# Unread matmul products in five waits of TensorE, in a two-layer vision kernel

## The chip, the cores and the metric

The kernel runs on one core of a Trainium2 chip. The metric is the device time of one execution in microseconds (us). Engines are called as the profile calls them: PE is TensorE, PEld its weight loads, DVE is VectorE, ACT is ScalarE, POOL is GpSimd, SP is SyncE, which issues DMAs here.

## What is computed

The input x is 4 x 96 x 48 x 48, float32. Two layers are added to it one after the other, each behind a group norm (32 groups of 3 channels):

```python
# layer 0, per pixel: cosine similarity with a 13 x 13 window, top 8, softmax, weighted sum
x = x + L0(gn(x))        # enhanced = agg + layernorm(x); out = enhanced + w2 relu(w1 enhanced + b1) + b2
# layer 1: projection, 3x3 depthwise conv, four scans with 16 states, layer norm, gate,
# 1x1 conv (c1), 3x3 depthwise conv (c2), 1x1 conv (c3), squeeze-and-excite factor s
xz = in_proj(gn(x)); xi, z = split(xz)
ys = y1 + y2 + y3 + y4                       # the four scans of silu(conv(xi))
u  = layernorm(ys) * z
t  = c3(relu(bn2(c2(relu(bn1(c1(u)))))))
s  = sigmoid(se2(relu(se1(mean(t)))))
x  = x + t + t * s
```

## The kernel before

A loop runs over the 4 images of the batch (`Fori` on each engine, about 1273 us an iteration). Each engine has its own program and its own branch back to the loop's head; order between engines is by semaphores that are waited for by hand. No planner is involved: what stands in TensorE's program is run in that order, and a wait holds all that is behind it on TensorE.

In one iteration TensorE does, in this order:

- Norms of layer 0: `norm_half` (L915) makes sums of squares in two halves, then deviations from the mean in two halves, then, behind VectorE's copies and ScalarE's squares, the variances in two halves. Each half is three products of 96x384.
- Window tiles: 18 tiles of 8 x 16 pixels, pipelined over `TILES + 2` steps. Step t makes `sims(t)` (L942, L946), `aggregate(t - 2)` (L958), `turn_keys(t)` (transposes, L969), `turn_weights(t - 1)` (transposes, L979) and `turn_aggregate(t - 2)` (L986). `turn_keys(1)` waits for ScalarE's copy of the keys of tile 0 (L617), which is queued behind ScalarE's work for the layer norm.
- FFN: two planes of w1 and one of w2 (L883; a plane is six chunks of 384 columns).
- Group norm of layer 1: `channel_mean` (L903) waits for VectorE's statistics of x after layer 0, `channel_var` (L907) for VectorE's second moments; ScalarE and VectorE then make the normed input, and the in_proj planes (L883) wait for that.
- Convolution, projections, and the scans: 18 runs of 16 pieces, some 940 us, in which TensorE broadcasts rows into PSUM and adds up y.
- Layer norm of y and gate (L1161), then c1 (three planes, L883). c1's first half waits for VectorE's first gated half (L1529), its second for the second half.
- c2 as nine diagonal taps (L883), c3 (L1161), then `se1` (L1198) and `se2` (L1201), two one-column products of the squeeze factor. After them ScalarE makes the sigmoid, VectorE the output, ScalarE issues its store, and the next iteration begins: VectorE norms the next image (L1262), ScalarE squares it (L579), and L915 waits for that.

`mm` is `nc.tensor.matmul`. A float32 product is issued as two MATMUL records with a weight load each. PSUM has 8 banks; `PS[:, bank, 0:CH]` is one bank's first 384 columns.

Of the kernel before, what the change touches and what calls it, by code (L numbers as in the profile page):

```python
# [35 lines left out]
CH = ROWS * W  # L36
# [27 lines left out]
FIRST_CUBIC_AT, FIRST_LOG1P_AT, FIRST_DLT_AT, FIRST_CUMSUM_AT, FIRST_UX_AT = 10, 10, 11, 12, 14  # L64
REST_AT, REST_LO_AT, FIRST_C_AT = 2, 5, 4
CUBIC_AT, LOG1P_AT, DLT_AT, CUMSUM_AT, UX_AT = 3, 2, 3, 4, 13
LN_1E12 = 27.631021115928547
CUB_SCALE = 3 ** -0.5
LOG_MARGIN = 6e-8
# [51 lines left out]
def build(nc, x, pack, back, xpw, masks, maskq, sels, out):  # L121
# [3 lines left out]
    with ExitStack() as ctx:  # L125
# [7 lines left out]
        PK = sb("packed_weights", [128, PWIDTH])  # L133
# [13 lines left out]
        PS = ctx.enter_context(nc.psum_tensor("psum", [128, 8, 512], f32))  # L147

        def w(name, rows=128, lo=0, n=None):
            at, width = PCOL[name]  # L150
            return PK[0:rows, at + lo:at + lo + (width - lo if n is None else n)]
# [714 lines left out]
        def _(pe):  # L866
            mm = nc.tensor.matmul
            ident = w("ident")
# [18 lines left out]
            def cut(ap):  # L887
                return lambda c: ap[:, c * CH:(c + 1) * CH]
# [6 lines left out]
            def taps(pad, diag):  # L895
# [2 lines left out]
                         lambda c, k=k: v[:, c * ROWS + k // 3:c * ROWS + k // 3 + ROWS, k % 3:k % 3 + W])  # L898
                        for k in range(9)]

            def channel_mean(b, k):
                pe.wait_ge(gn_mv.sem, gn_mv.at(b, k))
                mm(PS[0:C, 7, 0:1], w("gmean", C), small(MV), start=True, stop=True).then_inc(gn_mean.sem, 1)  # L903

            def channel_var(b, k):
                pe.wait_ge(gn_vc.sem, gn_vc.at(b, k))
                mm(PS[0:C, 7, 1:2], w("gmean", C), small(VC), start=True, stop=True).then_inc(gn_var.sem, 1)  # L907
# [3 lines left out]
            with pe.Fori(0, BATCH) as b:  # L911
# [20 lines left out]
                def sims(t):  # L932

                    i, j = divmod(t, NT_X)
                    ky, kx = key_origin(i, j)
                    mask = (kind(i, NT_Y) * 3 + kind(j, NT_X)) * KEYS
                    pe.wait_ge(k_ready.sem, k_ready.at(b, t + 1))
                    if t >= 2:
                        pe.wait_ge(exp_ready.sem, exp_ready.at(b, t - 1))
                        pe.wait_ge(rest_ready.sem, rest_ready.at(b, t - 1))  # L940
                    for hf in range(2):
                        mm(PS[:, 2 * (t % 2) + hf, 0:KEYS // 2], tb("query", t, C),  # L942
                           xn_img[:, ky + 10 * hf:ky + 10 * hf + 10, kx:kx + KEY_X], start=True, stop=False,
                           skip_group_check=True)
                    for hf in range(2):
                        last = mm(PS[:, 2 * (t % 2) + hf, 0:KEYS // 2], MQ[:, :],  # L946
                                  MK[:, mask + hf * KEYS // 2:mask + (hf + 1) * KEYS // 2], start=False, stop=True,
                                  skip_group_check=True)
                    last.then_inc(s_ready.sem, 1)
# [39 lines left out]
                for t in range(TILES + 2):  # L989
                    if t < TILES:  # L990
                        sims(t)
                    if t >= 2:
                        aggregate(t - 2)
                    if t < TILES:
                        turn_keys(t)
                    if 1 <= t <= TILES:
                        turn_weights(t - 1)
                    if t >= 2:
                        turn_aggregate(t - 2)
# [7 lines left out]
                      halves=[(hid_ready, hid_ready.at(b, h + 3)) for h in range(2)])  # L1007


                channel_mean(b, 2)  # L1010
                channel_var(b, 2)
                pe.wait_ge(xg_ready.sem, xg_ready.at(b, 3))
                plane([(w("in_a", C), cut(u(FG, L, C)))], 128, xi_psum, halves=())
                plane([(w("in_b", C), cut(u(FG, L, C)))], 128, xi_psum,
# [142 lines left out]
                def half_plane(lhs_rhs, rows, bank, h, done):  # L1157

                    for c in range(3 * h, 3 * h + 3):
                        for k, (lhs, rhs) in enumerate(lhs_rhs):  # L1160
                            last = mm(PS[0:rows, bank + c % 3, 0:CH], lhs, rhs(c), start=(k == 0),  # L1161
                                      stop=(k == len(lhs_rhs) - 1))
                    last.then_inc(done.sem, 1)
# [16 lines left out]
                for h in range(2):  # L1180
                    pe.wait_ge(yvar_ln.sem, yvar_ln.at(b, h + 1))
                    half_plane([(w("z_b", C), cut(ZG[0:C, :]))], 64, 3 * h, h, z_psum)
                for k in range(3):
                    plane([(wb("c1a", 128, k * 128, 128), cut(u(YA))),
                           (wb("c1bm", 128, k * 128, 128), cut(u(YB)))], 128, c1_psum,
                          halves=[(c1_pad, c1_pad.at(b, 2 * k + h - 1)) if k else (u_ready, u_ready.at(b, 2 * h + 2))
                                  for h in range(2)])
# [4 lines left out]
                for h in range(2):  # L1192
# [7 lines left out]
                pe.wait_ge(se1_ready.sem, se1_ready.at(b))  # L1200
                mm(PS[0:C, 7, 3:4], wb("se2", E // 4), small(SE1, E // 4), start=True, stop=True)\  # L1201
                    .then_inc(se2_psum.sem, 1)


        @block.vector
        def _(dve):
# [5 lines left out]
            v.memset(small(LEAST, 128), 1e-36)  # L1212
            v.memset(small(LNC, 128), LN_1E12).then_inc(setup_v.sem, 1)
            dve.wait_ge(loaded.sem, LOADS)
# [467 lines left out]
```

## Time and profile before

| | us |
|---|---|
| median of 3 runs | 5106.96 (5103.11 to 5109.41) |
| the profiled execution | 5114.31 |
| its span (first to last instruction) | 5112.3 |
| PE busy | 3596.1 (70%) |
| DVE busy | 4408.0 (86%) |
| ACT busy | 3600.2 (70%) |
| POOL busy | 3818.2 (75%) |

Busy times are sums over the whole span. The profile also tells which share of TensorE's full clock was granted in each stretch: 1.00 is 2.4 GHz, 0.50 is 1.2 GHz, and a value between means that the stretch holds both. "Idle before" an instruction, in square brackets in a timeline, is the time that its engine stood still ahead of it, with what ended it.

### The profile page before, as it was taken

To read this page: it belongs to the slowest core of one execution; us is meant where nothing else is said; L and a number is where in the kernel's file an instruction comes from. 1 tells how busy PE (TensorE), PEld (TensorE's weight loads), DVE (VectorE), ACT (ScalarE), POOL (GpSimd) and SP (SyncE) were. 2 spreads that over 40 slices of the span, in tenths; PEclk is the share of its full clock that TensorE was granted. 3 is DMA by queue.
4 is the path that set the end of the run, shared out by engine and by line. 5 is a ranking of instruction groups with operands and counts; after the bars stand their busy time and mean duration, and the time that the engine had idled before them with its cause. 6 is when DMAs were issued, how large, how long until landed. Compare 5 with 4: busy or idle time off the path is not lost.

```text
span 5112.3 us, 52151 instructions
## 1 busy us (share of the span) xinstructions
PE 3596.1 (70%) x12340; PEld 1737.7 (34%) x12340; DVE 4408.0 (86%) x3932; ACT 3600.2 (70%) x4625; POOL 3818.2 (75%) x2252
## 2 busy tenths in 40 slices
PE   7766666669876666666987666666688766666668
PEld 5322222224532222222453222222245322222224
DVE  5699999996569999999656999999955699999995
ACT  5688888872568888886256888878625688887862
POOL 3399999991339999999133999999913499999980
PEclk8899999999889999999988999999998899999999
DMA  0222222220022222222002222222200222222210
GB/s 27 50 76 81 75 78 74 76 71 10 8 58 72 81 71 82 73 78 65 9 8 58 75 81 72 81 71 81 62 10 8 61 75 78 75 81 73 79 59 14
DMA packets 121790, 308.51 MB, mean 60 GB/s; under 512 B 24660, under 2 KB 25428, under 8 KB 120372
## 3 DMA queue, kind: packets, MB, share of 16 engines
q1 hardware_dynamic: 121012, 301.34, 19.6%
q10 hardware_dynamic: 448, 3.54, 0.2%
q8 instruction: 114, 1.87, 0.2%
q14 instruction: 216, 1.77, 0.1%
HBM read 291.80 MB, written 5.90 MB: 58 GB/s over the span
## 4 chain that ended last, share of the span: by engine, by line
issue 31%; PE 22%; DVE 22%; ACT 17%; POOL 6%; DVEq 1%; ACTq 1%; DMA 0%; POOLq 0%; SPq 0%
DVE work L1481 10%; DVE psum L1467 7%; PE psum L883 7%; ACT work L763 5%; ACT work L749 5%; POOL work L515 3%; PE psum L1161 3%; PE psum L1115 3%; POOL work L530 2%; PE psum L958 2%; ACT L749 2%; PE psum L1088 2%; PE psum L942 1%; DVE work L1355 1%; ACT small L761 1%
## 5 line engine op out<-in xcount | busy, mean ns | idle before, releaser
L515 POOL TENSOR_TENSOR work<-work 128x768 f32<-128x768 f32 x1152 | 2077.5, 1820 | 35.3 <-ACT work L763 35.3
L1115 PE MATMUL psum<-work,packed_weights 128*128 128x512 f32 (+1 forms) x4608 | 1781.8, 511 | 106.9 <-DVE work L1425 26.2
L1088 PE MATMUL psum<-b_c_split_rows,state_selectors 96*128 96x512 bf16 x3168 | 805.9, 339 | 1216.6 <-DVE work L1481 1128.2
L530 POOL TENSOR_TENSOR work<-work,c_rows_spread 128x768 f32<-128x768 f32 x720 | 1317.6, 1830 | 172.4 <-DVE work L1481 172.2
L749 ACT ACTIVATE work<-work,neg_a 128x768 f32<-128x768 f32 x1152 | 1010.2, 926 | 607.0 <-PE psum L1115 590.2
L1481 DVE TENSOR_TENSOR_SCAN work<-work,small,psum 128x768 f32<-128x768 f32 x768 | 1388.6, 1808 | 42.5
L763 ACT ACTIVATE work<-work,small,neg_a 128x768 f32<-128x768 f32 x1152 | 1147.9, 1023 | 24.2
L1115 PEld LDWEIGHTS psum<-work,packed_weights 128*128 128x128 f32 x4608 | 824.0, 199 | 865.9 <-issue 615.5
L1467 DVE TENSOR_TENSOR psum<-work,psum 128x768 f32<-128x768 f32 x1152 | 1083.4, 940 | 14.4 <-POOL work L515 14.4
L1088 PEld LDWEIGHTS psum<-b_c_split_rows,state_selectors 96*128 96x128 bf16 x3168 | 200.6, 99 | 1797.6 <-DVE work L1481 1566.5
L1481 DVE TENSOR_TENSOR_SCAN work<-work,psum 128x768 f32<-128x768 f32 x384 | 671.3, 1748 | 5.9
L1491 DVE TENSOR_TENSOR work<-work,psum 128x768 f32<-128x768 f32 x432 | 407.6, 944 | 11.8 <-PE psum L1088 11.8
L476 POOL COPY work<-work 96x128 f32<-96x128 f32 x72 | 20.7, 287 | 423.9 <-DVE work L1274 423.9
L497 POOL TENSOR_TENSOR work<-work 128x768 f32<-128x768 f32 x72 | 130.2, 1808 | 225.6 <-ACT work L700 225.6
L1355 DVE SCALAR_TENSOR_TENSOR work<-work,packed_weights 128x2304 f32<-128x2304 f32 (+1 forms) x120 | 247.1, 2059 | 4.2
L489 POOL TENSOR_TENSOR work<-work 128x560 f32<-128x560 f32 x72 | 98.4, 1367 | 181.2 <-ACT work L613 181.2
L763 ACT ACT_TABLE_LOAD x148 | 189.9, 1283 | 2.6
L749 ACT ACT_TABLE_LOAD x144 | 184.8, 1283 | 2.5
L761 ACT ACTIVATE small<-work 128x1 f32<-128x1 f32 x768 | 143.3, 187 | 25.4 <-DVE work L1404 25.4
L506 POOL TENSOR_TENSOR work<-work,scan_input 128x768 f32<-128x768 f32 x72 | 136.8, 1899 | 24.0 <-DVE work L1394 24.0
L883 PE MATMUL psum<-work 128*128 128x384 f32 x432 | 140.4, 486 | 5.6 <-ACT work L840 5.6
L1295 DVE MAX8 small<-psum 128x8 f32<-128x560 f32 x72 | 54.0, 750 | 78.5 <-PE psum L946 78.3
(180 smaller groups left out, 3823.6 us busy)
## 6 DMA issues: line engine op xcount, KB each, us to landing
c_rows_spread<-c_rows SPq DMA_DIRECT2D x1440, 192.0 KB, 3.3
scan_input<-in_x SPq DMA_DIRECT2D x5, 864.0 KB, 5.8
b_c_split_rows<-work SPq DMA_DIRECT2D x24, 144.0 KB, 2.7
out<-work ACTq DMA_DIRECT2D x4, 864.0 KB, 4.8
b_c_split_rows<-work SPq DMA_DIRECT2D x24, 96.0 KB, 2.1
c_rows<-dt_and_c_rows SPq DMA_DIRECT2D x4, 384.0 KB, 3.6
packed_weights<-in_pack SPq DMA_DIRECT2D x1, 1188.0 KB
b_c_split_rows<-work SPq DMA_DIRECT2D x24, 48.0 KB, 1.9
```

The source lines that it names most:

```text
L515: nc.gpsimd.tensor_tensor(ring(G, t), ring(G, t), u(UX[r % 2], PC), ALU.mult)\
L530: nc.gpsimd.tensor_tensor(ring(A, t), ring(G, t), CR[:, k * PC:(k + 1) * PC], ALU.mult)\
L749: f(ring(A, t), u(DL[r % 2], PC), ACT.Exp, scale=NA[:, k:k + 1]).then_inc(a_ready.sem, 1)
L761: f(CARRY[:, m:m + 1], U[:, last:last + 1], ACT.Copy).then_inc(carried.sem, 1)
L763: f(ring(G, t), u(CS[r % 2], PC), ACT.Sigmoid, scale=NA[:, k:k + 1], bias=small(LNC, 128))\
L883: last = mm(PS[lo:lo + rows, c, 0:CH], lhs, rhs(c), start=(k == 0), stop=(k == len(lhs_rhs) - 1))
L1088: last = mm(PS[:, bank + c0 // 512, 0:cw], spread, PBC[:, 2 * which + s, at + c0:at + c0 + cw], start=True, stop=True)
L1115: last = mm(PS[:, Y_BANK + c0 // 512, 0:cw], ident, ring(A, t)[:, c0:c0 + cw], start=(n == 0 and not (r >= 1 and joined(r - 1))), stop=(n ...
L1355: v.scalar_tensor_tensor(out=image(acc), in0=src, scalar=wk, in1=image(acc), op0=ALU.mult, op1=ALU.add)\
L1467: v.tensor_tensor(vk, ring(G, t), vk, ALU.mult).then_inc(v_ready.sem, 1)
L1481: v.tensor_tensor_scan(hk, dk, wk, CARRY[:, n:n + 1] if i > 0 else 0.0, ALU.mult, ALU.add)\
L1491: v.tensor_tensor(ak, gk, two_banks(C_BANK), ALU.mult).then_inc(ch_dve.sem, 1)
```

## The change

TensorE gets 40 further products in each iteration: 128x128 by 128x384, float32, of the identity with the first 384 columns of the packed weights, into a bank that holds nothing needed at that point. Nothing reads them, and no semaphore tells of them.

- 18 behind `se2`, as the last of the iteration (bank 6)
- 5 in step 1 of the tiles, behind `sims(1)` and ahead of `turn_keys(1)` (bank 7)
- 8 behind the FFN, ahead of `channel_mean` (bank 6)
- 3 behind `channel_var`, ahead of the wait for the normed input (bank 6)
- 6 behind the last part of z, ahead of c1 (bank 6)

```diff
@@ -64,6 +64,7 @@
 CUBIC_AT, LOG1P_AT, DLT_AT, CUMSUM_AT, UX_AT = 3, 2, 3, 4, 13
+UNREAD_SEAM, UNREAD_TILE, UNREAD_STATS, UNREAD_NORM, UNREAD_GATE = 18, 5, 8, 3, 6
@@ -898,6 +899,11 @@
+            def unread_in(bank, count):
+
+                for _ in range(count):
+                    mm(PS[:, bank, 0:CH], ident, PK[:, 0:CH], start=True, stop=True, skip_group_check=True)
+
             def channel_mean(b, k):
@@ -989,6 +995,8 @@
                 for t in range(TILES + 2):
                     if t < TILES:
                         sims(t)
+                    if t == 1:
+                        unread_in(7, UNREAD_TILE)
                     if t >= 2:
                         aggregate(t - 2)
@@ -1007,8 +1015,10 @@
+                unread_in(6, UNREAD_STATS)
                 channel_mean(b, 2)
                 channel_var(b, 2)
+                unread_in(6, UNREAD_NORM)
                 pe.wait_ge(xg_ready.sem, xg_ready.at(b, 3))
@@ -1180,6 +1190,7 @@
                     half_plane([(w("z_b", C), cut(ZG[0:C, :]))], 64, 3 * h, h, z_psum)
+                unread_in(6, UNREAD_GATE)
                 for k in range(3):
@@ -1200,6 +1211,7 @@
                 mm(PS[0:C, 7, 3:4], wb("se2", E // 4), small(SE1, E // 4), start=True, stop=True)\
                     .then_inc(se2_psum.sem, 1)
+                unread_in(6, UNREAD_SEAM)
```

## Rows read from the trace of the kernel before

**Rows 1.** The page, 40 equal slices: TensorE's granted clock in tenths.
```profile
PEclk8899999999889999999988999999998899999999
```

**Rows 2.** Stretches of batch 1: busy times, then granted clock (PEclk), DMA share, GB/s.
```profile
core 0: us, PE busy (x) PEld busy (x) DVE busy (x) ACT busy (x) POOL busy (x), PEclk, DMA share, GB/s
...
1283.00:1289.00 6.00, 0.51 (x3) 0.39 (x2) 2.76 (x2) 1.80 (x3) 0.00 (x0) 0.50 0.09 25
...
1296.00:1302.00 6.00, 5.39 (x9) 2.54 (x10) 0.00 (x0) 4.09 (x4) 0.00 (x0) 0.50 0.00 0
...
1310.00:1316.00 6.00, 5.67 (x9) 2.67 (x10) 1.55 (x2) 3.66 (x3) 1.72 (x4) 0.50 0.00 0
...
1324.00:1333.00 9.00, 8.34 (x34) 6.65 (x35) 4.59 (x11) 5.28 (x14) 4.57 (x7) 0.50 0.00 1
1334.00:1398.00 64.00, 61.80 (x431) 47.27 (x429) 46.02 (x111) 36.52 (x90) 32.31 (x44) 1.00 0.01 2
1399.00:1405.00 6.00, 5.56 (x10) 2.59 (x10) 2.90 (x2) 1.22 (x1) 0.00 (x0) 0.50 0.00 0
...
1423.00:1432.00 9.00, 4.93 (x10) 2.98 (x11) 4.55 (x9) 0.26 (x1) 2.35 (x1) 0.50 0.01 5
```

**Rows 3.** Timeline of PE, seam and tiles of batch 1: start, us, line, count, idle before.
```profile
1283.38 0.48 PE L1201 MATMUL psum<-small,back_weights 48*96 48x1 f32 x2 [0.35 <-ACT small L857]
1296.61 11.16 PE L915 MATMUL psum<-work,packed_weights 96*96 96x384 f32 x24 [12.76 <-ACT work L579]
1310.34 7.25 PE L915 MATMUL psum<-work,packed_weights 96*96 96x384 f32 x12 [2.57 <-DVE work L1272]
...
1324.66 1.05 PE L969 MATMUL psum<-packed_weights,work 96*112 96x96 f32 x5 [3.81 <-ACT work L617]
...
1333.66 1.16 PE L942 MATMUL psum<-work 96*128 96x280 f32 x4
...
1337.57 1.21 PE L942 MATMUL psum<-work 96*128 96x280 f32 x4
```

**Rows 4.** Batch 0: timeline of PE around the same places, and one stretch.
```profile
34.38 4.11 PE L915 MATMUL psum<-work,packed_weights 96*96 96x384 f32 x12 [2.57 <-DVE work L1272]
...
45.56 1.05 PE L969 MATMUL psum<-packed_weights,work 96*112 96x96 f32 x5 [3.81 <-ACT work L617]
...
48.00:76.00 28.00, 28.00 (x110) 22.07 (x109) 12.42 (x28) 10.55 (x26) 10.37 (x15) 0.50 0.00 1
```

**Rows 5.** Timeline of PE, last tile and FFN of batches 0 and 1.
```profile
129.59 0.31 PE L986 MATMUL psum<-packed_weights,work 128*96 128x128 f32 x1 [0.41 <-DVE work L1306]
130.34 15.72 PE L883 MATMUL psum<-work,packed_weights 96*96 96x384 f32 x48 [0.43 <-DVE work L1324]
...
1398.67 0.45 PE L986 MATMUL psum<-packed_weights,work 128*96 128x128 f32 x1 [0.41 <-DVE work L1306]
1399.56 18.63 PE L883 MATMUL psum<-work,packed_weights 96*96 96x384 f32 x48 [0.44 <-DVE work L1324]
```

**Rows 6.** Timeline of PE, group norm of layer 1, batch 1.
```profile
1424.34 0.48 PE L903 MATMUL psum<-small,packed_weights 96*96 96x1 f32 x2 [6.15 <-DVE small L1244]
...
1428.04 10.33 PE L883 MATMUL psum<-work,packed_weights 96*128 96x384 f32 x24 [2.05 <-DVE work L1262]
```

**Rows 7.** Timeline of PE, DVE and ACT, gate and c1, batch 0.
```profile
1205.52 10.65 PE L883 MATMUL psum<-work,back_weights 128*128 128x384 f32 x24 [5.20 <-DVE work L1529]
...
1209.38 1.40 DVE L1529 SCALAR_TENSOR_TENSOR work<-work,packed_weights,psum 64x1152 f32<-64x1152 f32 x1
...
1212.34 1.31 ACT L840 ACTIVATE work<-psum,small 128x1152 f32<-128x1152 f32 x1 [11.25 <-PE psum L883]
1216.21 1.32 ACT L840 ACTIVATE work<-psum,small 128x1152 f32<-128x1152 f32 x1 [2.56 <-PE psum L883]
```

**Rows 8.** Timeline of PE, last batch: the last product.
```profile
5102.66 0.48 PE L1201 MATMUL psum<-small,back_weights 48*96 48x1 f32 x2 [0.35 <-ACT small L857]
```

**Rows 9.** TensorE's branch to the loop's head: ns min/median/max, first and last start.
```profile
L911 PEldq COMPARE_BRANCH  x1: 3342/3342/3342, 1283.5 to 1283.5; - x1
```

## The prediction

> **What bounds the kernel now.** I read the page's clock row first. TensorE is granted 0.8 to 0.9 of full speed in the slices where one batch ends and the next begins, and almost all of it elsewhere [rows 1]. In the long scan stage that makes up some 940 us of each batch the chain of waits runs through VectorE, so a slow TensorE costs nothing there. The question is only what happens in the short stages around it, where TensorE's own work is the chain. The second view is a table of stretches of the batch 0 to batch 1 seam with the granted clock of each [rows 2]: 0.50 is 1.2 GHz, 1.00 is 2.4 GHz. The clock is at 1.2 in the seam, in the first norm planes (1296 to 1302), again in the variance planes (1310 to 1316), again in the first window tiles (1324 to 1333) and around the second group norm (1423 to 1432). Before each of these TensorE had stood still. The third view is TensorE's timeline [rows 3]: the 12.76, 2.57 and 3.81 us holes are those idle times, and each ends on a result of another engine. Then the dense work runs at half speed: a tile takes 3.91 us at 2.4 GHz (1333.66 to 1337.57) and the mixed piece at 1324.66 takes 9.0 us. Batch 0 is worst: the clock fell in the 3.81 us hole and stayed at 1.2 through five tiles, 48 to 76 us and beyond [rows 4].
>
> **Price of one unread product.** Two MATMUL records of 384 float32 columns. The dense c1 planes hand over six such products every 3.87 us (ScalarE's reads at 1212.34 and 1216.21) [rows 7], 0.645 us each at 2.4 GHz. The 12 records of L915 (six products) take 4.11 us in batch 0 at 2.4 GHz and 7.25 us in batch 1 mostly at 1.2 [rows 3, 4], so 1.29 us each when slow. Forty products are added per batch. How soon the clock rises once dense work begins: the first norm planes started at 1296.61 and still had 0.50 up to 1302 [rows 2, 3]. The c1 planes took 6.8 us from 1205.52 to the first read at 1212.34, against 3.87 and 0.2 of latency at 2.4 GHz [rows 7]; slow time costs half of itself, so 2 x 2.75 = 5.5 us of it were slow. I take 5.5 us.
>
> **Seam, 18 products, batches 1 to 3.** They queue behind L1201, whose second matmul ends at 1283.86. The clock is 1.2 by then [rows 2]. 5.5 us slow make 4.3 products, the other 13.7 take 8.8 us: the end is 1283.9 + 14.3 = 1298.2, 1.6 us after the norm's squares are ready (1296.61). But then the norm planes run at 2.4: six products in 3.9 us plus 0.2 of latency give 1302.3 for the second logarithm, against 1303.93 now (12 records of L915 at 1.2, then partly 2.4). Net -1.6 us; with an earlier rise up to -2.9, with a later one 0. TensorE's branch back to the loop's head takes 3.34 us [rows 9] and now hides in the idle time. It would cost if it came after the last unread product; I take it as hidden, since it started at 1283.5 while L1201's matmuls, queued before it, ran on to 1283.86: the sequencer is ahead of the array. Bound 0 to +3.4.
>
> **Variance planes.** The gap before them is ScalarE's and VectorE's chain (2.57 us) and stays; no product fills it. The clock fell in just such a gap now. I expect that it falls again some 1.2 us into these planes rather than ahead of them, because they start 1.6 us earlier against the same fall. Six products: 1.8 fast, 2.7 slow in 3.4 us, 1.5 fast: 5.6 us instead of 7.25. -1.6 us, bounds 0 (slow throughout) and -3.1 (fast throughout, 4.11).
>
> **Tiles, 5 products.** 3.2 us at 2.4 GHz in a hole of 3.81 us: no delay, and the clock is high when they start (batch 0's variance planes run at it [rows 4], the others' end at it by the last term). Slow, they would need 6.4 us and delay L969 by 2.6. Batches 1 to 3: the piece from 1324.66 to 1333.66 has 9.0 us at 1.2; at 2.4 it is one tile of 3.91 and the two transposes ahead of it, about 5.0, and I take 5.7 since GpSimd's subtraction and VectorE's copy come between. -3.3 each, bounds -4 and +2.6. Batch 0: from L969 at 45.56 to the last L986 at 129.90 are 84.3 us; with 5.7 and the 65.4 us that batch 1 needs from 1333.66 to 1399.1 [rows 3, 5] it is 71.1. -13.2 us.
>
> The trace shows 1.00 over 1334 to 1398, a stretch full of transposes [rows 2]. By the Trainium skill (TensorE: Matmul & The Clock Gate, Part 4: PE-mode transpose) transposes don't count as a busy TensorE for the clock. If that held here, the products of the hole would lift the clock and the tiles would let it fall, and the -13.2 and the -3.3 would be gone. The row speaks against it; it is a rival below.
>
> **End of the tiles.** Nothing is added here. The two FFN planes take 15.72 us in batch 0 and 18.63 in batch 1, where the clock fell in the thin last tiles and was 0.50 from 1399 to 1405 [rows 2, 5]: 2.9 us. Which batch pays moves with the times. Batch 0 didn't pay and may (+1.4, half of it); the other three did and may not (-1.5 each). Bounds 0 to +2.9 and -2.9 to 0.
>
> **Group norm, 8 and 3 products.** The hole before the channel mean is 6.15 us and begins behind dense fast work [rows 6], so the 8 products take 5.2 us and end 1.0 us early. The 3 behind the channel variance take 1.9 us in a hole of 2.05 [rows 6], if fast. Between the two groups there are 2.6 us of standstill and two one-column products, a gap like the one in which the clock fell above. If it holds, the 24 records of L883 need not start slow: they take 10.33 us now, against twelve products at 0.645 = 7.7 plus 0.2, -2.4. If it falls there, the 3 products end up to 1.1 us late, and part of the planes is slow: -1.1. I take -1.8 per batch, bounds +1.8 (all three products slow) and -2.4.
>
> **Gate, 6 products.** 3.9 us in a hole of 5.20 behind dense work [rows 7]: no delay. The first half of c1 then needs 3.87 instead of 6.8 us, but the second half waits for VectorE's product, 1209.38 + 1.40 = 1210.8, and hands over at 1210.8 + 3.87 + 0.2 = 1214.85 instead of 1216.21. -1.4 us, and not the 2.9 that the clock alone would give; from there each half follows the last, so it is kept. Bounds 0 and -1.5.
>
> **The tail.** The loop body's 18 seam products also follow the last batch, where nothing needs them. L1201 ends at 5103.1 [rows 8] and they at 5103.1 + 14.3 = 5117.4, while the span ends at 5112.3. +5.1 us, bounds +2.4 (all fast) and +14 (all slow).
>
> **The sum**, against the profiled execution: batch 0: -13.2 + 1.4 - 1.8 - 1.4 = -15.0. Batches 1 to 3: -1.6 - 1.6 - 3.3 - 1.5 - 1.8 - 1.4 = -11.2 each, -33.6. Tail +5.1. Together -43.5: the span of 5112.3 becomes 5068.8, and the execution's own 5114.3 becomes 5070.8. The median of the runs shown, 5107.0, lies 7.3 under that execution. I put the difference down to batch 0's long slow stretch (84.3 us from L969 to the last L986, where batch 1 needs 1399.1 - 1324.66 = 74.5), whose length in other executions isn't shown. The changed kernel no longer has it, so its time should be that of the sum: 5070, and against the median -37 us (0.7%).
>
> **Rivals.** (1) The clock stays low again. The 5 products begin slow because the clock fell ahead of or in the variance planes and hasn't risen. Then L969 is 2.6 us late and batches 1 to 3 get -1.6 + 0 + 2.6 - 1.5 - 1.8 - 1.4 = -3.7 each: -15.0 - 11.1 + 5.1 = -21, 5093. For it: the clock did fall in gaps of 2.57 us. Against it: dense work follows each. (2) The transposes don't hold the clock: 13.2 + 3 x 3.3 less gain, about 5094. Against it: the row of 1.00 over 64 us. (3) Slower: unread products don't lift the clock at all, or the array is not what it follows. The 18 then take 23.2 us, end at 1307.1 and make the norm planes 10.5 us late: 3 x 10.5 + 4 x 2.6 in the tiles + 14 in the tail = +56, about 5170. It decides from the point where the seam products end more than the 6.5 us late that the stages behind them give back, at about 1303. Against it: planes of the same form lift the clock everywhere. (4) No change: TensorE's speed in these stages is hidden by other engines, as it partly is in the gate; 5107. Against it: the chain ends on TensorE in each [rows 3, 5].
>
> **Chances.** Forecast with its bounds 0.83, rival 1 0.06, rival 2 0.03, no change 0.05, slower 0.03. Its bounds: every phase-dependent term at its poor end (0, 0, -3.3, 0, -1.1, -1.4 for the three batches, batch 0 at -12.8, tail +5.6) gives -24.6, 5090; the good ends (-2.9, -3.1, -4, -2.9, -2.4, -1.5; batch 0 at -17.1; tail +4) give -63.5, of which I allow nine tenths at once: 5057. The range 5057 to 5090 leaves out the rivals. 0.2% is 10 us, about what a measurement of this kernel can tell from no change: faster 0.91, same 0.06, slower 0.03.
>
> **What would show it.** Right: granted clock 1.00 from about 5.5 us into the seam products and over all tiles of batch 0; no slow tiles; the second logarithm 1.6 us earlier after L1201; the FFN's end to the mean unchanged; the c1 hand-overs 1.4 us earlier; TensorE last to end, 5 us behind the store. Wrong: L969, L903 or the c1 planes later against their producers, the norm planes starting over 3 us late, or a fall of the clock inside the tiles.

## The result, and the profile after

| | median, us | ratio to before, 95% |
|---|---|---|
| before, in the comparison with the change | 5105.03 (5101.05 to 5109.41) | |
| the change | 5060.23 (5055.72 to 5071.57) | 0.992 [0.9903, 0.9936] |
| the change once more, beside 25 runs of before (median 5099.31) | 5063.39 (5059.14 to 5067.54) | 0.9924 [0.991, 0.9938] |

Two further runs of before, slow ones of 6938 and 8741 us, are left out of the 25. The change is faster by 0.8%. Its profiled execution took 5071.57 us with a span of 5069.8, 42.5 less than the span of before; the forecast for it was 5070.8 and 5068.8.

TensorE's granted clock, forty slices, on the page of the changed kernel [rows 1]:

```profile
PEclk9999999999999999999999999999999999999999
```

No slice is at 8 tenths any more in this profile. Stretches of the changed kernel (columns as in rows 2; 42 to 156 is batch 0, the rest up to 1470 the seam and batch 1, the last row the norm planes' end in batch 2) [rows 2, 4]:

```profile
core 0: us, PE busy (x) PEld busy (x) DVE busy (x) ACT busy (x) POOL busy (x), PEclk, DMA share, GB/s
42.00:140.00 98.00, 94.10 (x556) 65.44 (x555) 61.08 (x131) 54.42 (x117) 37.97 (x51) 1.00 0.00 1
...
144.00:148.00 4.00, 3.83 (x8) 2.36 (x9) 3.02 (x4) 0.26 (x1) 0.16 (x1) 0.57 0.00 0
...
1274.00:1277.00 3.00, 3.00 (x6) 1.55 (x5) 2.30 (x2) 0.62 (x2) 0.00 (x0) 0.50 0.00 0
1278.00:1297.00 19.00, 16.80 (x52) 8.77 (x50) 5.33 (x5) 11.77 (x10) 0.00 (x0) 1.00 0.16 50
1298.00:1301.00 3.00, 3.00 (x6) 1.28 (x5) 0.58 (x1) 1.79 (x2) 1.72 (x4) 0.50 0.00 0
1302.00:1380.00 78.00, 74.95 (x495) 55.34 (x494) 55.02 (x126) 48.55 (x113) 37.88 (x50) 1.00 0.01 1
1381.00:1470.00 89.00, 82.82 (x254) 42.61 (x255) 43.83 (x44) 47.90 (x46) 12.22 (x6) 1.00 0.12 31
...
2554.00:2560.00 6.00, 5.95 (x10) 2.74 (x11) 1.26 (x1) 3.66 (x3) 1.72 (x4) 0.50 0.00 0
```

The tiles of batch 0 and of batch 1 are at full clock from end to end, and so are the norm planes, the FFN and the second group norm of batch 1. Three places in these rows are still slow: the seam products at 1274 to 1277, the start of the variance planes (1298 to 1301, and 2554 to 2560 in batch 2), and a piece of batch 0's second group norm (144 to 148). The table below shows more: batch 0's own variance planes, and the FFN of batches 2 and 3, which gains nothing.

TensorE's timeline of the changed kernel. The lines have moved: L905 is the unread product, L921 was L915, L975 was L969, L948 was L942, L884 was L883, L909 and L913 are the mean and the variance of the group norm, L1212 was L1201. First batch 0, then the gate, then the seam and batch 1 [rows 3 to 7], then the end of the last batch [rows 8]. The view of the gate opens at 1193 and so shows 8 of the 12 records of its six products:

```profile
45.83 3.49 PE L905 MATMUL psum<-packed_weights 128*128 128x384 f32 x10
49.71 0.62 PE L975 MATMUL psum<-packed_weights,work 96*112 96x96 f32 x5 [0.39 <-ACT work L618]
...
121.28 15.72 PE L884 MATMUL psum<-work,packed_weights 96*96 96x384 f32 x48 [0.44 <-DVE work L1336]
136.84 5.33 PE L905 MATMUL psum<-packed_weights 128*128 128x384 f32 x16
...
144.51 3.71 PE L905 MATMUL psum<-packed_weights 128*128 128x384 f32 x6
148.06 7.91 PE L884 MATMUL psum<-work,packed_weights 96*128 96x384 f32 x24
...
1192.66 2.74 PE L905 MATMUL psum<-packed_weights 128*128 128x384 f32 x8
...
1196.54 4.14 PE L884 MATMUL psum<-work,back_weights 128*128 128x384 f32 x12 [1.13 <-DVE work L1541]
...
1201.85 18.33 PE L884 MATMUL psum<-work,back_weights 128*128 128x384 f32 x56 [1.18 <-DVE work L1541]
...
1273.12 0.33 PE L1212 MATMUL psum<-small,back_weights 48*96 48x1 f32 x2 [0.35 <-ACT small L858]
1273.38 13.57 PE L905 MATMUL psum<-packed_weights 128*128 128x384 f32 x36
1286.82 7.98 PE L921 MATMUL psum<-work,packed_weights 96*96 96x384 f32 x24
...
1297.36 5.80 PE L921 MATMUL psum<-work,packed_weights 96*96 96x384 f32 x12 [2.57 <-DVE work L1284]
...
1306.37 3.49 PE L905 MATMUL psum<-packed_weights 128*128 128x384 f32 x10
1310.24 0.62 PE L975 MATMUL psum<-packed_weights,work 96*112 96x96 f32 x5 [0.39 <-ACT work L618]
...
5056.00 13.54 PE L905 MATMUL psum<-packed_weights 128*128 128x384 f32 x36
```

Five products ahead of L975 leave 0.39 us of idle time where 3.81 stood, and L975 still waits for ScalarE and not for them. Behind the seam the norm planes run in 7.98 us instead of 11.16. The variance planes stand behind the same 2.57 us as before and take 5.80 instead of 7.25. The gate's planes now come in two pieces with VectorE's L1541 (L1529 before, the gated half) as the releaser of both. In the last batch the products are the last thing on the chip.

Where the 42.5 us come from. Each line below is the change in the distance between two instructions of the timelines: the seam goes from the end of `se2` (in batch 0 from the span's start) to the second logarithm of the first norm planes; the variance planes from their start to their last logarithm; the tiles from `turn_keys(1)` to the last `turn_aggregate`; the FFN from the last `turn_aggregate` to VectorE's x; the group norm from the channel mean to the depthwise convolution; the gate from the first gated half to c1's second hand-over.

| us | forecast, b0; b1 to b3 | batch 0 | batch 1 | batch 2 | batch 3 |
|---|---|---|---|---|---|
| seam and norm planes | 0; -1.6 | +1.0 | -2.6 | -2.8 | -2.7 |
| variance planes | 0; -1.6 | +3.2 | -1.5 | +0.1 | +0.2 |
| tiles | -13.2; -3.3 | -13.2 | -3.3 | -3.2 | -3.3 |
| FFN | +1.4; -1.5 | 0.0 | -2.9 | 0.0 | 0.0 |
| group norm | -1.8; -1.8 | -0.7 | -2.6 | -2.9 | -1.2 |
| depthwise to the first scan | none | +0.5 | -1.5 | 0.0 | -1.5 |
| gate and c1 | -1.4; -1.4 | -1.2 | -1.4 | -1.4 | -1.4 |
| batch in all | -15.0; -11.2 | -10.4 | -16.1 | -10.4 | -10.2 |

These are -47.1, and the tail gives 4.6 back: 9.16 us from the last `se2` to the end before, 13.71 after. (What the lines lack, up to 0.3 us a batch, is mostly the stretch from c1's second hand-over to `se2`, which is 0.15 to 0.22 us shorter in each batch.)

### The profile page after: what moved, and what is told of

Same layout as the page of the kernel before. It is cut to its first block, busy times and chain, and to the rows that moved or that the text cites. A ratio compares the mean times of both kernels' runs of the same rounds, so it can differ in the third digit from the quotient of the medians.

```text
span 5069.8 us, 52791 instructions
## 1 busy us (share of the span) xinstructions
PE 3669.8 (72%) x12660; PEld 1772.6 (35%) x12660; DVE 4407.7 (87%) x3932; ACT 3600.0 (71%) x4625; POOL 3818.3 (75%) x2252
## 4 chain that ended last, share of the span: by engine, by line
issue 32%; PE 22%; DVE 22%; ACT 17%; POOL 6%; DVEq 1%; ACTq 1%; DMA 0%; POOLq 0%; SPq 0%
DVE work L1493 10%; DVE psum L1479 7%; PE psum L884 6%; ACT work L764 5%; ACT work L750 5%; POOL work L516 3%; PE psum L1171 3%; PE psum L1125 3%; POOL work L531 2%; ACT L750 2%; PE psum L964 2%; PE psum L1098 1%; ACT small L762 1%; PE psum L948 1%; PE psum L905 1%
## 5 line engine op out<-in xcount | busy, mean ns | idle before, releaser
L1493 DVE TENSOR_TENSOR_SCAN work<-work,small,psum 128x768 f32<-128x768 f32 x768 | 1389.3, 1809 | 42.5
L1479 DVE TENSOR_TENSOR psum<-work,psum 128x768 f32<-128x768 f32 x1152 | 1084.2, 941 | 14.4 <-POOL work L516 14.4
L1493 DVE TENSOR_TENSOR_SCAN work<-work,psum 128x768 f32<-128x768 f32 x384 | 671.4, 1749 | 5.9
L884 PE MATMUL psum<-work 128*128 128x384 f32 x432 | 140.4, 486 | 5.6 <-ACT work L841 5.6
L1416 DVE TENSOR_TENSOR_SCAN work<-work,psum 128x768 f32<-128x768 f32 x68 | 121.4, 1785 | 0.1
```

Source lines behind the costliest of these rows:

```text
L884: last = mm(PS[lo:lo + rows, c, 0:CH], lhs, rhs(c), start=(k == 0), stop=(k == len(lhs_rhs) - 1))
L1479: v.tensor_tensor(vk, ring(G, t), vk, ALU.mult).then_inc(v_ready.sem, 1)
L1493: v.tensor_tensor_scan(hk, dk, wk, CARRY[:, n:n + 1] if i > 0 else 0.0, ALU.mult, ALU.add)\
```

## Experiments: is it the clock, and what must a product be?

**rows32.** The products keep their number, place and 384 columns, and use 32 rows of the array.

```diff
-                    mm(PS[:, bank, 0:CH], ident, PK[:, 0:CH], start=True, stop=True, skip_group_check=True)
+                    mm(PS[:, bank, 0:CH], w("ident", 32), PK[0:32, 0:CH], start=True, stop=True, skip_group_check=True)
```

> All 40 products as in the change, but over 32 rows (partitions) in place of 128: the same columns, so the same time on the array at a given clock. Theory (the gain is the clock's, and the clock follows how much of the array works): the clock stays low, 18 products take 23 us, the norm planes start 23 us behind the squeeze factor's product and not 13; about 5150. Rival (any product that occupies TensorE lifts the clock, or the gain comes from TensorE's queue being kept filled): as the changed kernel, 5060.

Measured: 5162.99 us, 1.0119 [1.0095, 1.0144], slower than before. A stretch of its first seam (columns as in rows 2):

```profile
1284.00:1305.00 21.00, 21.00 (x34) 10.96 (x33) 4.24 (x3) 4.78 (x4) 0.00 (x0) 0.50 0.15 45
```

TensorE's timeline there:

```profile
1282.63 23.40 PE L905 MATMUL psum<-packed_weights 32*128 32x384 f32 x36
1305.96 4.79 PE L921 MATMUL psum<-work,packed_weights 96*96 96x384 f32 x7
```

TensorE was busy for all of the 21 us and got 0.50 of its clock. Its tiles take 74.5 to 74.6 us in every batch, so the five products ahead of them bring the tiles nothing either. So the products' presence, their instructions and their columns don't bring the gain; the rows do. What is left is the cost that they have without the clock: 23.40 us for 18, and norm planes that start 23.3 us behind `se2` instead of 12.7. Rival 3 priced just that at 23.2 us, 10.5 us a seam and about 5170 in all, and a kernel in which its condition holds measures 5163 (5168.68 in the profiled execution, the one that the rival's sum was made for). In the change itself the condition doesn't hold.

**tile_only.** Only the 5 products ahead of `turn_keys(1)`.

```diff
-UNREAD_SEAM, UNREAD_TILE, UNREAD_STATS, UNREAD_NORM, UNREAD_GATE = 18, 5, 8, 3, 6
+UNREAD_SEAM, UNREAD_TILE, UNREAD_STATS, UNREAD_NORM, UNREAD_GATE = 0, 5, 0, 0, 0
```

> Only the 5 products ahead of turn_keys(1) are left, the other four groups are gone. Theory (the products keep TensorE's clock at 2.4 GHz, and the tiles behind them run on it): from turn_keys(1) to the last turned aggregate 71.1 us in every batch (84.3 and 74.5 in the profile before), everything ahead of and behind it as before: norm stage 7.3 us behind the squares, FFN 19.2 or 16.3 us. About -20 us, 5085. Rival (the tile stage is set by VectorE and GpSimd, and the gain is elsewhere): tile stage unchanged, 5105.

Measured: 5083.25 us, 0.9965 [0.9953, 0.9978]. A stretch of its batch 0, the tiles:

```profile
44.00:116.00 72.00, 68.74 (x472) 51.88 (x470) 51.71 (x123) 42.65 (x105) 37.87 (x50) 1.00 0.01 1
```

`turn_keys(1)` of batch 0 in TensorE's timeline:

```profile
45.36 0.62 PE L975 MATMUL psum<-packed_weights,work 96*112 96x96 f32 x5 [0.38 <-ACT work L618]
```

The tiles take 71.13 us in batch 0 (84.34 before) and 71.12 to 71.14 in the others (74.46 to 74.52), also in batches 1 to 3, where the variance planes ahead of them are as slow as before (7.24 to 7.33). The FFN takes 16.29 in every batch (19.20 to 19.22 before in batches 1 to 3). That FFN gain was not expected. Five products, 3.2 us of TensorE's time in a hole of 3.81, carry two fifths of the whole gain (16.2 us of 38.3, next section). The tiles of all nine profiles with these products agree, in 36 batches: 71.10 to 71.28 us. Without them, or with 32 rows, the tiles take 74.1 to 75.4 us, and in batch 0 also 84.34 (before), 84.36 (norm_only) and 93.45 (seam_only). Batch 0's tiles are at 74.6 in rows32 and 74.4 in gate_only, whose products don't help the tiles. Of the 13.2 us of batch 0 some 3.3 are thus a gain like that of the other batches, and the other 9.9 hang on how slow batch 0 of that one execution of before was. Rivals 1 and 2 both fail here: the clock is up when the tiles begin, and it stays at 1.00 over 72 us with transposes in every tile. By the Trainium skill (TensorE: Matmul & The Clock Gate, Part 4: PE-mode transpose) transposes don't count as work of TensorE for the clock in the same way. Here some 25 of the 68.7 busy us are transposes, and the clock doesn't fall in the stretch; whether the ordinary products between them would hold it alone, no run separates.

## Experiments: the parts alone

Three kernels, each with one part of the change, and the change once more, in one comparison with 25 runs of before (median 5099.31).

```diff
-UNREAD_SEAM, UNREAD_TILE, UNREAD_STATS, UNREAD_NORM, UNREAD_GATE = 18, 5, 8, 3, 6
+UNREAD_SEAM, UNREAD_TILE, UNREAD_STATS, UNREAD_NORM, UNREAD_GATE = 18, 0, 0, 0, 0   # seam_only
+UNREAD_SEAM, UNREAD_TILE, UNREAD_STATS, UNREAD_NORM, UNREAD_GATE = 0, 0, 8, 3, 0    # norm_only
+UNREAD_SEAM, UNREAD_TILE, UNREAD_STATS, UNREAD_NORM, UNREAD_GATE = 0, 0, 0, 0, 6    # gate_only
```

> Only the 18 products behind the squeeze factor; the other four groups are gone. Theory (they shorten the norm planes by 3.2 us but start them 0.6 us late, three times, and cost 4.6 us at the kernel's end; the next wait, ahead of the variance planes, gives part of it back): 0 to -4 us against before, 5096 to 5100. Rival (the seam's clock carries into the tiles): tile stage at 71.1 us, 5080.

> Only the 8 and 3 products around the group norm. Theory: in_proj's planes run fast, from the channel mean to the depthwise 12.9 to 14.3 us against 15.0 to 17.1 before: 2 us in each of four batches, -8: 5092. Rival (the 3 products end late as in the changed kernel and take it all back): 5100.

> Only the 6 products ahead of c1. Theory: c1's first half is read 4.2 us behind its start against 6.8 to 7.0 and its second 5.3 behind that against 3.9, since that half waits for VectorE: 1.3 us in each of four batches, -5: 5095. Rival (c1's whole slow time is won): -11, 5089.

> The changed kernel once more. Theory (its executions differ in where in the first batch the clock falls, and in how the three others follow from it): a median of 5058 to 5061, the tile stage 71.1 us in every batch of this profile too, and a difference from the other profile of the changed kernel in batch 0's norm planes and in the batches' lengths alone. Rival (the first profile was a lucky one for the tiles): a batch with 74.5 us or more.

| | median, us | ratio, 95% | of its before, us |
|---|---|---|---|
| seam_only | 5094.02 | 0.9989 [0.998, 0.9999] | -5.3 |
| norm_only | 5090.96 | 0.9981 [0.9972, 0.9991] | -8.4 |
| gate_only | 5090.87 | 0.9982 [0.9972, 0.9991] | -8.4 |
| tile_only | 5083.25 | 0.9965 [0.9953, 0.9978] | -16.2 |
| sum of the four | | 0.9917 | -38.3 |
| again (the change) | 5063.39 | 0.9924 [0.991, 0.9938] | -35.9 |

The parts add up within the width of the intervals, which are some 10 us wide for each part: no large share of the gain needs two parts at once, and an effect of a few us can't be seen this way. norm_only came out as expected. seam_only gains slightly more than its theory's 0 to 4 us, and its rival is out: its tiles take 74.1 to 74.2 us in batches 1 to 3, so the seam's clock doesn't carry into them. gate_only lies nearer to its rival (5089) than to its theory (5095), and its interval holds both. Its own stage doesn't give the rest: in its profile c1 gains 1.2 to 1.4 us a batch, and batches 1 to 3 are 6.3, 3.9 and 6.3 us shorter, because variance planes (4.15, 5.84, 4.15) and FFN (17.98, 19.25, 17.99), which no product touches, are faster too. That they begin at other moments against the clock's fall is the likely reason, and is argued from this one profile. norm_only shows the opposite in its profile: the group norm gains 2.9 and 1.2 us in batches 2 and 3, and yet these batches are within 0.2 us of before, because their scans take 985.9 us at a granted clock of 0.944 where before took 982.4 at 0.96. What lowers the clock there is not shown. For seam_only the profiled execution took 5118.68, above all its ten timed ones (5091.5 to 5103.3): its batch 0, which has no unread product ahead of its tiles, fell into the slow tiles, and deeper than before. A stretch of that batch in its profile:

```profile
46.00:90.00 44.00, 42.73 (x163) 32.22 (x163) 21.89 (x46) 19.02 (x44) 15.56 (x21) 0.50 0.00 1
```

Its tiles took 93.45 us there. That the timed executions are 15 us and more shorter fits the view that batch 0's tiles are not always slow in them; no timed run has a profile, so this is argued and not shown.

The change once more missed the expected median (5058 to 5061) by 2.4 us, and kept the expected tiles: 71.1 to 71.2 us in all four batches. Its profile, with a span of 5062.0, differs from the first in more than was expected. The clock row of its page has two slices at 8 tenths:

```profile
PEclk9999999999999999999998999999999899999999
```

Its FFN takes 16.29 us in every batch, where the first profile has 19.18 and 19.21 in batches 2 and 3, and its variance planes take 7.20, 5.84, 5.84 and 7.38. So two profiles of one kernel differ by as much as the small stages of the next sections do between kernels.

## Experiments: what the seam is worth inside the change

**no_seam** leaves out the 18 seam products, **seam14** makes 14 of them.

```diff
-UNREAD_SEAM, UNREAD_TILE, UNREAD_STATS, UNREAD_NORM, UNREAD_GATE = 18, 5, 8, 3, 6
+UNREAD_SEAM, UNREAD_TILE, UNREAD_STATS, UNREAD_NORM, UNREAD_GATE = 0, 5, 8, 3, 6    # no_seam
+UNREAD_SEAM, UNREAD_TILE, UNREAD_STATS, UNREAD_NORM, UNREAD_GATE = 14, 5, 8, 3, 6   # seam14
```

> The changed kernel without the 18 products behind the squeeze factor. Theory (each group works by itself): the norm planes run slow again, some 2.6 us more in batches 1 to 3, the tail's 4.6 us are saved, so 3 us more than the changed kernel: 5063. Rival (the tiles need the seam's clock, so its loss loses the tile gain too): tile stage back at 74.5, 5075 or more.

> 14 products in place of 18 behind the squeeze factor, all else as in the change. Theory (the last four are too many: they end 0.6 us after the squares are ready, and 2.6 us of the tail are theirs): they end 2 us early, the clock holds over that gap, norm planes start at 12.75 us: 3 x 0.6 + 2.6 = 4.4 us less than the change, 5056. Rival (the clock falls in that gap): norm planes slow, 3 x 2.6 - 2.6 = 5 us more, 5065.

Measured: no_seam 5060.26 us, 0.9916 [0.9899, 0.9932]; seam14 5059.64, 0.9916 [0.99, 0.9933]. Neither can be told from the change, though 18 of its 40 products are gone in one of them. no_seam lies nearer to its theory (5063) than to its rival, and its tiles stay at 71.2 us. seam14 lies between its theory (5056) and its rival (5065): its norm planes take 5.84 us to the second logarithm in all three batches behind a seam, where the change takes 4.1, so the clock did fall in that gap, and the variance planes take 4.15 in two of them. The first profile of the change suggests why the seam is worth nothing. Without the seam products the second logarithm comes 19.1 us behind `se2` (12.82 + 6.24 in batch 3) and the variance planes take 5.84, 24.9 together. With them it is 17.4 (13.29 + 4.08) and 7.51, again 24.9 in that batch. What the seam products win in the norm planes is lost in the variance planes, where the clock falls anyway, and the batches are equally long: 1262.9 in no_seam, 1262.8 and 1262.9 in batches 2 and 3 of the change. Batch 1 of the change keeps the 1.5 us (variance planes 5.84); the rest of its 6.0 us against no_seam (1256.9) is a fast FFN and a fast group norm. The change pays 4.55 us in the tail. The loss is not a rule: in the second profile of the change batches 1 and 2 keep the 1.5 us as well (5.84), batch 3 loses it (7.38).

TensorE's timeline of no_seam, the norm planes of batch 1:

```profile
1284.28 10.03 PE L921 MATMUL psum<-work,packed_weights 96*96 96x384 f32 x24 [12.86 <-ACT work L580]
```

The same of seam14, with the seam ahead of it:

```profile
1267.58 0.33 PE L1212 MATMUL psum<-small,back_weights 48*96 48x1 f32 x2 [0.35 <-ACT small L858]
1267.83 10.99 PE L905 MATMUL psum<-packed_weights 128*128 128x384 f32 x28
1281.35 9.68 PE L921 MATMUL psum<-work,packed_weights 96*96 96x384 f32 x24 [2.52 <-ACT work L580]
1293.59 4.11 PE L921 MATMUL psum<-work,packed_weights 96*96 96x384 f32 x12 [2.57 <-DVE work L1284]
```

ScalarE's first instruction of the next iteration, in its timeline of the kernel before:

```profile
1294.10 1.28 ACT L579 ACT_TABLE_LOAD   x1 [9.21 <-issue]
```

The same in no_seam, where `se2` ended at 1271.4:

```profile
1281.77 1.28 ACT L580 ACT_TABLE_LOAD   x1 [9.16 <-issue]
```

The same in the change:

```profile
1284.31 1.28 ACT L580 ACT_TABLE_LOAD   x1 [9.67 <-issue]
```

The same in seam14:

```profile
1278.84 1.28 ACT L580 ACT_TABLE_LOAD   x1 [9.74 <-issue]
```

Against the end of `se2` ScalarE starts at 10.2 us before (1294.10 - 1283.86), 10.4 in no_seam, 10.9 in the change (1284.31 - 1273.45) and 10.9 in seam14 (1278.84 - 1267.91). In seam14 TensorE then idles for 2.52 us until ScalarE's squares are there, so its products end in time, and yet the planes are not earlier than in the change (13.44 against 13.37 us behind `se2`). So the 0.6 us by which the norm planes start late are ScalarE's and not the queue of products. In seam_only it is the other way round: its 18 products take 14.6 to 14.7 us, and the planes start with their end, 14.4 us behind `se2`. The idle time is put down to issue, that is to ScalarE's way through its branch to the loop's head. TensorE's branch, at this moment, takes 3.50 us in the change and 6.06 in seam14. The group of its branch, columns as in rows 9, in the change:

```profile
L917 PEldq COMPARE_BRANCH  x1: 3500/3500/3500, 1281.1 to 1281.1; - x1
```

The same group in seam14:

```profile
L917 PEldq COMPARE_BRANCH  x1: 6060/6060/6060, 1273.0 to 1273.0; - x1
```

It ends at 1284.6 and 1279.1, while the products run to 1286.95 and 1278.8: it is hidden, in seam14 by ScalarE's lateness. That the branches of two engines delay each other would explain the 0.6 us, but no run separates them.

## Experiments: filling what is still slow

Three places are left: the hole before the variance planes, the thin last tiles ahead of the FFN, and the group norm, whose third product ends late.

**var3** makes three products ahead of the variance planes' wait:

```diff
+                unread_in(6, 3)
                 pe.wait_ge(dev_ready.sem, dev_ready.at(b))
```

**ends** makes one each in the last two steps of the tiles:

```diff
+                    if t == TILES:
+                        pe.wait_ge(exp_ready.sem, exp_ready.at(b, TILES - 1))
+                        pe.wait_ge(rest_ready.sem, rest_ready.at(b, TILES - 1))
+                        unread_in(0, 1)
+                    if t == TILES + 1:
+                        unread_in(0, 1)
```

**stats9** makes 9 instead of 8 ahead of the channel mean, and **filled** is all three together:

```diff
-UNREAD_SEAM, UNREAD_TILE, UNREAD_STATS, UNREAD_NORM, UNREAD_GATE = 18, 5, 8, 3, 6
+UNREAD_SEAM, UNREAD_TILE, UNREAD_STATS, UNREAD_NORM, UNREAD_GATE = 18, 5, 9, 3, 6
```

> The change plus 3 unread products in the 2.6 us wait ahead of the variance planes, the one wait where the clock fell that the change leaves empty. Theory (each slow stage costs what its row shows): the six variance products take 4.15 us from first to second logarithm in every batch, against 7.3, 5.8, 7.5 and 7.5 in the changed kernel, so 11 to 12 us less: 5049. Rival (what is won in one stage comes back in the next, because the clock then falls somewhere else): those planes are fast but the FFN or the in_proj planes lose as much, 5060.

> The change plus one unread product in each of the two thin steps at the end of the tiles. Theory: the clock no longer falls there and the FFN takes 16.3 us from the last turned aggregate to x1 in every batch (19.2 in batches 2 and 3 of the changed kernel): 5.8 us less, 5054. Rival as for var3: 5060.

> 9 products in place of 8 ahead of the channel mean. In the changed kernel the 3 products behind the channel variance ended 1.1 us late in three batches, since the clock fell in the 2.6 us between the two groups. Theory: that hole is 0.65 us shorter, the clock holds, in_proj starts 3.7 us behind the mean in every batch (4.9, 3.4, 4.8, 4.8): 3.4 us less, 5057. Rival: it falls there all the same, 5060.

> All of it at once: 18, 5, 9, 3 and 6 products as in the change with stats9, the 3 ahead of the variance planes and the two at the end of the tiles. Theory: every stage at its fast length (second logarithm 4.1, variance 4.15, tiles 71.1, FFN 16.3, in_proj start 3.5, planes to the depthwise 9.4), batches 1 to 3 at 1255 us each against 1262.9, batch 0 6 us less: 5040 in the median. Rival (the losses only move): 5055.

Measured, beside 7 runs of before (median 5099.56; the row of again is from the comparison above, median of before 5099.31), with the stages of each profile in us, batches 0 to 3:

| | median | ratio, 95% | variance planes | FFN | channel mean to in_proj | batch 1, 2, 3 |
|---|---|---|---|---|---|---|
| change | | | 7.33, 5.84, 7.49, 7.51 | 16.29, 16.29, 19.18, 19.21 | 4.90, 3.40, 4.83, 4.81 | 1256.9, 1262.8, 1262.9 |
| again | 5063.39 | 0.9924 [0.991, 0.9938] | 7.20, 5.84, 5.84, 7.38 | 16.29 in all | 3.40, 3.40, 3.40, 4.91 | 1258.9, 1257.4, 1262.1 |
| var3 | 5058.21 | 0.9919 [0.9903, 0.9936] | 4.15 in all | 16.29, 19.18, 19.21, 19.17 | 3.40, 4.84, 4.81, 4.85 | 1259.4, 1259.5, 1259.5 |
| ends | 5059.32 | 0.9919 [0.9902, 0.9935] | 4.15, 7.45, 7.52, 7.45 | 16.29 in all | 3.40, 4.92, 4.91, 4.91 | 1259.6, 1259.5, 1259.6 |
| stats9 | 5056.72 | 0.9913 [0.9897, 0.993] | 7.04, 5.84, 7.53, 7.53 | 16.29, 16.29, 19.21, 19.22 | 3.40 in all | 1256.7, 1262.9, 1262.9 |
| filled | 5052.53 | 0.9904 [0.9887, 0.992] | 4.15 in all | 16.29, 16.29, 16.29, 17.98 | 3.40 in all | 1256.5, 1256.8, 1258.2 |

TensorE's timeline of var3, batch 1, variance planes and FFN:

```profile
1285.86 2.10 PE L905 MATMUL psum<-packed_weights 128*128 128x384 f32 x6
1288.59 4.11 PE L921 MATMUL psum<-work,packed_weights 96*96 96x384 f32 x12 [0.63 <-DVE work L1285]
...
1371.48 18.61 PE L884 MATMUL psum<-work,packed_weights 96*96 96x384 f32 x48 [0.44 <-DVE work L1337]
```

The same of stats9, the second group norm of batch 0:

```profile
136.20 5.97 PE L905 MATMUL psum<-packed_weights 128*128 128x384 f32 x18
142.52 0.33 PE L909 MATMUL psum<-small,packed_weights 96*96 96x1 f32 x2 [0.35 <-DVE small L1256]
...
143.73 2.18 PE L905 MATMUL psum<-packed_weights 128*128 128x384 f32 x6
145.92 8.01 PE L884 MATMUL psum<-work,packed_weights 96*128 96x384 f32 x24
```

The same of filled, the seam ahead of batch 3 and that batch's FFN:

```profile
3779.73 14.91 PE L905 MATMUL psum<-packed_weights 128*128 128x384 f32 x36
...
3887.69 17.42 PE L884 MATMUL psum<-work,packed_weights 96*96 96x384 f32 x48 [0.43 <-DVE work L1343]
```

Each filler does its own work in every batch: the variance planes in 4.11 us with 0.63 of idle time ahead of them, the FFN in 16.29, the three products of the group norm in 2.18 us instead of 3.71. And against the first profile of the change another stage takes a part back each time. With var3 the FFN stage of batch 1 goes from 16.29 to 19.18 (its 48 records take 18.61), so that batch is 2.5 us longer than the change's, while batches 2 and 3, whose FFN was slow already, keep the full 3.4. With ends the variance planes and the group norm of batch 1 turn slow. With stats9 batches 1 to 3 have the length of the change's. This is one profile for each kernel, and again shows a fast FFN in every batch with the same empty hole ahead of its variance planes. That losses move is thus seen between profiles and argued as an effect of the fillers. The medians speak for it: var3 and ends were expected at 5049 and 5054 if each filler kept its gain and at 5060 if losses only move, and measured 5058.21 and 5059.32. stats9 met its theory's 5057 with 5056.72, but its rival stood 3 us away, and its profile's batches didn't get shorter, so the number decides nothing. The three medians differ by 2.6 us, less than their intervals are wide.

filled keeps the most: 47 us under its before (0.9904), all four runs between 5049.56 and 5053.75, where the nine runs of the change lie at 5055.72 and above. Beside befores that agree within 0.3 us it lies 10.9 us under the change once more, though the intervals of the two ratios overlap. It still missed its theory (5040, every stage at its fast length) and lies nearer to its rival (5055); only batch 1's and batch 2's stages from the norm to in_proj are all at their fast length. In batch 3 the clock fell elsewhere: the seam products take 14.91 us and the FFN 17.98, and the scans of batch 2 take 984.0 us instead of 982.4.

## Why the prediction came out

5070 was forecast, with a range of 5057 to 5090; 5060 and 5063 were measured, 44.8 and 35.9 under the before of each comparison, for a forecast of 37 under the median and 43.5 in the profiled spans. The sign, the size and the mechanism held; three steps did not, and two of the sums that fit did so by luck.

**What held.** The tiles: 71.13 us in batch 0 for 71.1, -3.2 to -3.3 in batches 1 to 3, and tile_only shows that the five products alone do it. The FFN's end to the channel mean is unchanged at 6.02 us: 8 products fit in the hole. The gate: -1.2 to -1.4, with VectorE's second half as the releaser of the second piece, as the step said. The tail: +4.6 for +5.1.

**What fitted by luck.** The FFN: -2.9 over the four batches for -3.1, but as 0, -2.9, 0, 0 and not as +1.4 and three times -1.5, and in the second profile of the change it is -8.7. The group norm: -7.4 for -7.2, made up of batches in which the clock holds across the two one-column products and others in which it falls (144 to 148 at 0.57, three products in 3.71 us for 1.9); in the second profile it is -10.3. The forecast was an average over two cases for each, and the first profile happened to lie near both averages.

**"5.5 us slow" before the clock rises.** The 18 products take 13.57 us. At 0.645 each they would take 11.6, and since slow time costs half of itself, 2 x 1.96 = 3.9 us were slow at most; the row of 0.50 over 1274 to 1277 and of 1.00 from 1278 says nearly the same. The prediction also took the clock to be at 1.2 when they begin; over 1272 to 1274 of the changed kernel it is granted 1.00 and falls only behind that. The forecast was read off a single stretch, c1's first planes, and such stretches differ: in seam_only the same products take 14.6 to 14.7 us, close to the forecast 14.3. The products therefore end at 1286.95, with the squares and not 1.6 us behind them, and the seam's term is -2.7 instead of -1.6. What is late by 0.6 us is ScalarE, which the prediction didn't see.

**"-1.6, it falls again 1.2 us into these planes" (variance planes).** Wrong in three batches of four: +3.2 (forecast 0), -1.5, +0.1, +0.2. The hole of 2.57 us had nothing in it, and the clock fell in or behind it as before. I treated the terms as independent, each with its own phase; the pair no_seam and the change shows that they are not. In three of the six batches behind a seam in the two profiles of the change, the 24.9 us of norm and variance planes stay 24.6 to 24.9 when the first half is made faster, because the fall then lies over more of the second; in the other three the variance planes gained 1.5 us, as forecast.

**"I put the difference down to batch 0's long slow stretch."** The last step took the profiled execution of before to lie 7.3 us over the median because of the slow tiles, and the changed kernel to have no such difference. But its profiled execution is again the slowest of its four, 5071.57 against 5055.72 to 5062.69, with tiles that are fast throughout. The change once more has its profiled execution (5063.99) among the others, and that profile is 7.8 us shorter than the first, 5.4 of it in batch 2 (FFN, group norm and variance planes fast there). So which stages are slow differs from execution to execution, and the forecast for the median would have done better to keep the whole difference of the sum: 5107.0 - 43.5 = 5063.5. That the slow stages of timed executions differ in this way is argued, since they have no profile. This step cost 6.5 us of the 10 by which 5070 missed 5060. The rest stays open: two comparisons of the same kernel differ by 9 us against their befores, which no run resolves.

One term was not forecast at all: the depthwise convolution to the first scan is 1.5 us shorter in batches 1 and 3, and 0.5 longer in batch 0. That stretch, too, differs between profiles of the same kernel.

**Rivals.** 1 (clock low at the tiles) and 2 (transposes don't hold it) fall with the tiles' 71.13 us, 2 as a forecast of the time and not as a rule on transposes. 3 (unread products don't lift the clock) is real as a price, 5163 for 5170, and holds for 32 rows, not for 128. 4 (no change) falls with the interval, which ends at 0.9936.

## What to carry to other kernels

Where TensorE stands still for 2 to 6 us ahead of work that is on the path, look at the granted clock of the stretch behind the hole, and fill the hole with unread products that use all rows and end with the releaser; put them first where the longest TensorE-bound stage begins (here 5 products gave two fifths of the gain), and not in a loop's last stage, which pays for them at the end. Don't reckon with the full sum of such fillers: each of the three single ones here made its own stage fast and left the median within 7 us of the change, and all three together brought some 8 to 11 us of the some 20 that were expected. A change of this kind is judged by medians over many executions, since two profiles of the same kernel differed by 7.8 us in span, with other stages slow in each.

## What was new about the hardware

- The clock fell around an idle time of only 2.57 us (0.50 over 1310 to 1316) [rows 2, 3]; behind the same idle time in batch 0 the same planes ran in 4.11 us, so it had not fallen there [rows 4]. Behind the 3.81 us idle time of batch 0 it stayed low for five tiles, over 28 us in which TensorE was busy throughout [rows 4]. In seam_only it was at 0.50 for 44 us.
- A busy TensorE is not enough: 32-row products, back to back for 23.4 us, got 0.50; 128-row products of the same length were at 1.00 within 5 us of their start (1278 to 1297), in seam_only, where they began at 1302.64, it took longer (0.60 over 1306 to 1309).
- TensorE's branch to the loop's head took 3.3 us before, 3.5 in the change and 6.1 in seam14. The Trainium skill (Advanced Engine Details and Errata, Control Flow Timing) gives about 108 ns for a compare-and-branch; the trace shows thirty times that and more for this one, with 83 ns for the last of the four, which leaves the loop.
